# Softmax of a fused attention and feed-forward kernel, from normalised and transposed probabilities to a second, transposed score product

**Profiler page.** How to read it: one execution, slowest core, us unless ns; L and a number is a source line. 1 busy time by engine, 2 the same in 40 slices (tenths; PEclk the granted TensorE clock), 3 DMA queues, 4 the chain that set the end, 5 groups by cost and what they waited for, 6 DMA issues and landing times.

```text
span 1013.0 us, 20708 instructions
## 1 busy us (share of the span) xinstructions
PE 978.9 (97%) x7248; PEld 890.3 (88%) x7248; DVE 655.2 (65%) x1308; ACT 432.2 (43%) x1377; POOL 292.6 (29%) x197
## 2 busy tenths in 40 slices
PE   6899999999999999999998869999999999999997
PEld 6889989999999899899987649999999999999997
DVE  4687786786877867868767795444555544445443
ACT  4466666666666666666667751011111100111100
POOL 2554444444444444444444460000000000000000
PEclk7999999999999999999999989999999999999999
DMA  9442523424325234243264721111111111111111
GB/s 307 142 108 67 157 74 87 148 76 128 109 64 157 71 86 145 78 125 112 62 198 143 276 102 63 62 54 50 49 56 62 51 52 62 62 62 62 62 42 42
DMA packets 87173, 99.26 MB, mean 98 GB/s; under 512 B 12385, under 2 KB 78049, under 8 KB 86625
## 3 DMA queue, kind: packets, MB, share of 16 engines
q1 hardware_dynamic: 87136, 98.78, 31.7%
HBM read 50.50 MB, written 16.78 MB: 66 GB/s over the span
## 4 chain that ended last, share of the span: by engine, by line
PE 87%; DVE 4%; SPq 3%; DMA 2%; ACT 2%; issue 2%; POOL 0%; DVEq 0%; ACTq 0%
PE pj L564 17%; PE sc L625 15%; PE pj L726 13%; PE tb L592 10%; PE kvb L726 7%; PE sc L580 6%; PE pvb L606 5%; PE kvb L534 4%; PE kvb L530 4%; SPq L332 2%; PE pj L742 2%; PE tb L708 1%; DMA W_raw<-wq 1%; DVE Wb_lo L1008 1%; PE pj L625 1%
## 5 line engine op out<-in xcount | busy, mean ns | idle before, releaser
L466 POOL TENSOR_TENSOR prob<-prob,rinv 128x1024 f32<-128x1024 f32 x128 | 242.4, 1893 | 297.6 <-DVE rinv L1004 297.6
L791 ACT ACTIVATE prob<-sc,negmax 128x256 f32<-128x256 f32 x512 | 237.4, 477 | 161.7 <-DVE negmax L990 161.4
L990 DVE TENSOR_REDUCE negmax<-sc 128x2 f32<-128x512 f32 x256 | 164.4, 681 | 60.2 <-PE sc L580 60.2
L564 PE MATMUL pj<-xnT,W_hi 128*128 128x256 f32 x1024 | 194.4, 289 | 2.9 <-POOL W_lo L471 1.4
L564 PEld LDWEIGHTS pj<-xnT,W_hi 128*128 128x128 f32 x1024 | 158.1, 190 | 5.6 <-DVE xnT L982 2.8
L625 PE MATMUL sc<-W_hi,yhl 128*128 128x512 f32 x480 | 154.6, 398 | 0.3 <-ACT prob L791 0.3
L564 PE MATMUL pj<-xnT,W_lo 128*128 128x256 f32 x512 | 145.0, 283 | 0.0
L726 PE MATMUL pj<-Wb_hi,x2T 128*128 128x386 f32 x512 | 136.6, 342 | 0.0
L592 PE MATMUL tb<-ident,prob 128*128 128x128 f32 x1024 | 132.9, 273 | 0.0
L998 DVE COPY probT<-tb 128x512 f32<-128x512 f32 x192 | 124.7, 677 | 7.0 <-PE tb L592 6.9
L592 PEld LDWEIGHTS tb<-ident,prob 128*128 128x128 f32 x1024 | 115.2, 140 | 1.1 <-issue 0.4
(11 more groups left out here) (112 smaller groups left out, 1456.0 us busy)
## 6 DMA issues: line engine op xcount, KB each, us to landing
Qstack<-Qhl SPq DMA_DIRECT2D x384, 64.0 KB, 2.0
xb<-x SPq DMA_DIRECT2D x16, 512.0 KB, 5.6
ctxb_raw<-ctxT SPq DMA_DIRECT2D x16, 512.0 KB, 4.4
yT_scratch<-y_sb SPq DMA_DIRECT2D x64, 128.0 KB, 1.8
yraw<-yT_scratch SPq DMA_DIRECT2D x16, 512.0 KB, 4.6
x<-x SPq DMA_DIRECT2D x16, 512.0 KB, 3.3
out<-x SPq DMA_DIRECT2D x16, 512.0 KB, 2.6
Kstack<-Khl SPq DMA_DIRECT2D x192, 32.0 KB, 1.9
```

What stands on the lines that cost most here:

```text
L466: nc.gpsimd.tensor_tensor(p, p, rinv[:, s % 2, qc, :].rearrange("p (g o) -> p g o", o=1) .to_broadcast([P, G, T]), ALU.mult).then_inc(pn_o ...
L564: last = nc.tensor.matmul(pj[m % 2][:, 0:T], W1[w][:, k, m * P:(m + 1) * P], xnT[:, h, k, :], start=k == 0 and w == HI and h == HI, stop=k ...
L791: last = nc.scalar.activation(prob[:, 2 if qc else s % 2, g, :], sc[f % 2][:, i * T:(i + 1) * T], ACT.Exp, bias=negmax[:, s % 2, qc, g:g + 1],
L990: nc.vector.tensor_reduce(negmax[:, s % 2, qc, 2 * pair:2 * pair + 2], sc[f % 2][:].rearrange("p (g k) -> p g k", g=2), axis=AX.X, op=ALU.max,
```

**Starting point.**

- time, median of 3 (lowest to highest): 1015.51 us (1015.1 to 1016.6)
- span of the profiled execution: 1013.0 us, mean granted clock 0.988
- busy over the span: PE, DVE, ACT, POOL: 97%, 65%, 43%, 29%
- window 240 to 360 us (first stage), busy PE / DVE / ACT / POOL: 119.69 / 92.97 / 81.18 / 54.70 us
- window 480 to 600 us (end of the first stage), the same: 110.85 / 93.54 / 84.04 / 57.87 us
- window 600 to 660 us (start of the second stage), the same: 52.83 / 35.81 / 6.15 / 6.31 us
- chain that ended last, share of the span: PE 87%, DVE 4%
- DMA issues Qstack<-Qhl: 384 of 64.0 KB, median 2.0 us to landing

**Task.**

```python
def attn(query, key, value, Wq, bq, Wk, bk, Wv, bv, Wo, bo):
    Q = query @ Wq + bq
    K = key @ Wk + bk
    V = value @ Wv + bv
    Q = Q.reshape(B, S, NUM_KV, GROUPS, HEAD_DIM).transpose(0, 2, 3, 1, 4)   # 8 kv heads, 4 query heads each
    K = K.reshape(B, S, NUM_KV, HEAD_DIM).transpose(0, 2, 1, 3)
    V = V.reshape(B, S, NUM_KV, HEAD_DIM).transpose(0, 2, 1, 3)
    scores = einsum('bhgqd,bhkd->bhgqk', Q, K) / sqrt(HEAD_DIM)
    w = softmax(scores, axis=-1)
    y = einsum('bhgqk,bhkd->bhgqd', w, V)
    return y.transpose(0, 3, 1, 2, 4).reshape(B, S, EMBED) @ Wo + bo

x = x + tanh(g_xattn[0]) * attn(layernorm(x), ctx, ctx, ...)
x = x + tanh(g_ffn[0]) * ffn(layernorm(x), ...)     # base product, top-2 gate, low-rank experts
```

**Patch.** The probabilities are no longer transposed. A second score product (scores_t) has the keys on the output's partitions: Kstack holds the weights and Qstack streams 512 columns of two query heads. Two more stacked rows carry the negated maxima, as a high and a low part in Qstack against ones in Kstack, so the product comes out with the maximum subtracted. The maxima get there by a small transpose on VectorE, a DMA to DRAM and a DMA back into rows 96 and 97. ScalarE exponentiates 128 x 512 tiles from tb into probT and takes no sums. GpSimd adds the two chunks of keys; a product with ones gives the sums, on the partitions of the output; VectorE takes the reciprocal and multiplies when it takes the output from PSUM. Scores and maxima of a unit run one unit ahead. Queries and keys go through DRAM to the stacks in fewer, larger DMAs. At the end of the first stage two weight splits go from GpSimd to VectorE.

```diff
-            def key_stack(b, a):
-
+            def keys_out(b, a):
 
                 sp.wait_ge(klo_ok, 2 * b + a + 1)
-                for j in range(4):
-                    for quad, h in enumerate((HI, HI, LO)):
-                        sp.dma_start(Kstack[32 * quad:32 * quad + 32, 4 * a + j, :].bitcast(F32),
-                                     Khl[32 * j:32 * j + 32, h, a, :].bitcast(F32)).then_inc(ks_ld[4 * a + j], DMA)
-
-            def query_stack(b, pair, heads=range(G)):
-
+                sp.dma_start(k_dram[a], Khl[:, :, a, :].bitcast(F32)).then_inc(k_st[a], DMA)
+
+            def keys_in(b, a):
+
+                if not (isinstance(b, int) and b == 0):
+                    sp.wait_ge(st_full, E_FILLS * unit(b - 1, 4 * a + 4))
+                    sp.sem_inc(slots_read, 1)
+                sp.wait_ge(k_st[a], DMA * (b + 1))
+                for quad, h in enumerate((HI, HI, LO)):
+                    sp.dma_start(Kstack[32 * quad:32 * quad + 32, 4 * a:4 * a + 4, :].bitcast(F32),
+                                 k_dram[a][:, h, :].rearrange("(j d) t -> d j t", j=4)).then_inc(ks_ld[a], DMA)
+
+            def queries_out(b, pair):
 
                 sp.wait_ge(pj_free, pj_q(b, 2 * pair + 1) + 1)
-                for g in heads:
-                    for quad, h in enumerate((HI, LO, HI)):
-                        at = 2 * (pair % 2)
-                        sp.dma_start(Qstack[32 * quad:32 * quad + 32, at:at + 2, g, :].bitcast(F32),
-                                     Qhl[32 * g:32 * g + 32, pair % 2, h, :, :].bitcast(F32)).then_inc(qs_ld[pair % 2], DMA)
+                for m in range(2):
+                    sp.dma_start(q_dram[pair % 2, m], Qhl[:, pair % 2, :, m, :].bitcast(F32)).then_inc(q_st[pair % 2], DMA)
+
+            def queries_in(b, pair):
+
+                if not (isinstance(b, int) and b == 0 and pair < 2):
+                    sp.wait_ge(st_full, E_FILLS * (NKV * b + 2 * pair - 2))
+                    sp.sem_inc(slots_read, 1)
+                sp.wait_ge(q_st[pair % 2], 2 * DMA * (2 * b + pair // 2 + 1))
+                at = 2 * (pair % 2)
+                for quad, h in enumerate((HI, LO, HI)):
+                    sp.dma_start(Qstack[32 * quad:32 * quad + 32, at:at + 2, :, :].rearrange("p m g t -> p (m g) t").bitcast(F32),
+                                 q_dram[pair % 2][:, :, h, :].rearrange("m (g d) t -> d (m g) t", g=G))\
+                        .then_inc(qs_ld[pair % 2], DMA)
+
+            def maxima_out(b, s):
+
+                sp.wait_ge(mxt_ok, unit(b, s) + 1)
+                sp.dma_start(m_dram[s % 2], mxT[:, s % 2, :]).then_inc(m_st[s % 2], DMA)
+
+            def maxima_in(b, s):
+
+                sp.wait_ge(m_st[s % 2], DMA * (4 * b + s // 2 + 1))
+                for h in (HI, LO):
+                    sp.dma_start(Qstack[ROWS + h:ROWS + h + 1, s % AHEAD, :, :].bitcast(F32)
+                                 .rearrange("o g (c q t) -> o (g c) q t", c=2, q=4),
+                                 m_dram[s % 2].rearrange("(q i) t -> i q t", q=4)[8 * h:8 * h + 8, :, :]
+                                 .rearrange("(o i) q t -> o i q t", o=1)).then_inc(m_ld[s % 2], DMA)
...
+                    n1 = unit_after(b, s, last)
+                    if s % 2 == 0 and not (last and s == 6):
+                        pair = (1 + s // 2) % 4
+                        queries_in(b + (s == 6), pair)
+                    if s == 0:
+                        keys_in(b, 1)
+                    if s == 4 and not last:
+                        keys_in(b + 1, 0)
...
+                    if n1:
+                        maxima_out(*n1)
+                    if u1:
+                        store_y(*u1)
+                    if n1:
+                        maxima_in(*n1)
+                    if s % 2 == 1 and not (last and s > 3):
+                        pair = (2 + s // 2) % 4
+                        queries_out(b + (s > 3), pair)
+                    if s == 3 and not last:
+                        keys_out(b + 1, 0)
                     if s == 6 and not last:
-                        query_stack(b + 1, 0)
-                    if u2:
-                        store_y(*u2)
-                    if s == 0:
-                        key_stack(b, 1)
-                    if s == 4 and not last:
-                        key_stack(b + 1, 0)
+                        keys_out(b + 1, 1)
...
-            def normalise_p(b, s, qc):
-
-                pool.wait_ge(rinv_ok, 2 * unit(b, s) + qc + 1)
-                p = prob[:, 2 if qc else s % 2]
-                nc.gpsimd.tensor_tensor(p, p, rinv[:, s % 2, qc, :].rearrange("p (g o) -> p g o", o=1)
-                                        .to_broadcast([P, G, T]), ALU.mult).then_inc(pn_ok, 1)
+            def add_chunks(b, s, pair):
+
+                if pair == 0 and not (isinstance(b, int) and b == 0 and s == 0):
+                    pool.wait_ge(pv_full, unit(b, s))
+                pool.wait_ge(exp_ok, E_FILLS * unit(b, s) + 2 * pair + 2)
+                g = slice(2 * pair, 2 * pair + 2)
+                nc.gpsimd.tensor_tensor(psum_k[:, g, :], probT[:, s % 2, 0, g, :], probT[:, s % 2, 1, g, :],
+                                        ALU.add).then_inc(pk_ok, 1)
...
-            for i in (2, 3):
-                hi, lo, raw = wb_piece(i)[1]
-                pool.wait_ge(wbhi_ok[i], 1)
-                nc.gpsimd.tensor_tensor(lo, raw, hi.bitcast(F32), ALU.subtract).then_inc(wblo_ok[i], 1)
...
-                    pe.wait_ge(qs_ld[(s // 2) % 2], G * STACK * DMA * (2 * b + s // 4 + 1))
-                if f == 0:
-                    pe.wait_ge(ks_ld[s], STACK * DMA * (b + 1))
+                    pe.wait_ge(qs_ld[(s // 2) % 2], STACK * DMA * (2 * b + s // 4 + 1))
+                if f == 0 and s % 4 == 0:
+                    pe.wait_ge(ks_ld[s // 4], STACK * DMA * (b + 1))
                 if not (isinstance(b, int) and b == 0 and s == 0 and f < 2):
-                    pe.wait_ge(exp_ok, S_FILLS * unit(b, s) + f - 1)
+                    pe.wait_ge(max_ok, S_FILLS * unit(b, s) + f - 1)
                 for i in range(2):
                     last = nc.tensor.matmul(sc[f % 2][:, i * T:(i + 1) * T],
-                                            Qstack[0:STACK * DH, s % AHEAD, 2 * pair + i, qc * P:(qc + 1) * P],
-                                            Kstack[0:STACK * DH, s, :], start=True, stop=True)
+                                            Qstack[0:ROWS, s % AHEAD, 2 * pair + i, qc * P:(qc + 1) * P],
+                                            Kstack[0:ROWS, s, :], start=True, stop=True)
                 last.then_inc(s_full, 1)
 
-            def p_transpose(b, s, f):
-
-                qc, kc = f // 2, f % 2
-                pe.wait_ge(pn_ok, 2 * unit(b, s) + qc + 1)
+            def scores_t(b, s, f):
+
+                pair, kc = f // 2, f % 2
+                if f == 0:
+                    pe.wait_ge(m_ld[s % 2], 2 * DMA * (4 * b + s // 2 + 1))
                 if not (isinstance(b, int) and b == 0 and s == 0 and f < 2):
-                    pe.wait_ge(t_free[f % 2], T_FILLS // 2 * unit(b, s) + f // 2)
-                for g in range(G):
-                    last = nc.tensor.transpose(tb[f % 2][:, g * P:(g + 1) * P],
-                                               prob[:, 2 if qc else s % 2, g, kc * P:(kc + 1) * P], ident[:])
-                last.then_inc(t_full, 1)
+                    pe.wait_ge(exp_ok, E_FILLS * unit(b, s) + f - 1)
+                nc.tensor.matmul(tb[f % 2][:], Kstack[0:ROWS_M, s, kc * P:(kc + 1) * P],
+                                 Qstack[0:ROWS_M, s % AHEAD, 2 * pair:2 * pair + 2, :].rearrange("p g t -> p (g t)"),
+                                 start=True, stop=True).then_inc(st_full, 1)
 
             def pv(b, s):
 
-                for n in range(2):
-                    pe.wait_ge(t_free[n], T_FILLS // 2 * (unit(b, s) + 1))
+                pe.wait_ge(exp_ok, E_FILLS * (unit(b, s) + 1))
                 if s == 0:
                     pe.wait_ge(kv_free, KV_FILLS * (b + 1))
                 if not (isinstance(b, int) and b == 0 and s == 0):
                     pe.wait_ge(y_ok, unit(b, s))
                 for kc in range(TC):
                     for g in range(G):
-                        last = nc.tensor.matmul(pvb[DH * g:DH * (g + 1), 0:T], V[:, kc, s * DH:(s + 1) * DH],
-                                                probT[:, kc, g, :], start=kc == 0, stop=kc == TC - 1)
+                        nc.tensor.matmul(pvb[DH * g:DH * (g + 1), 0:T], V[:, kc, s * DH:(s + 1) * DH],
+                                         probT[:, s % 2, kc, g, :], start=kc == 0, stop=kc == TC - 1)
+                pe.wait_ge(pk_ok, 2 * (unit(b, s) + 1))
+                for g in range(G):
+                    last = nc.tensor.matmul(pvb[DH * g:DH * (g + 1), T:2 * T], ones[:], psum_k[:, g, :],
+                                            start=True, stop=True)
                 last.then_inc(pv_full, 1)
...
```

(244 more changed lines are left out.)

75 lines of the change are left out of this document (27 added, 48 removed).

**After the run.** Slower: a run takes 11.5% more time than it did.

The change made the kernel slower: 1132.78 us, median of 4 runs (1131.14 to 1135.73), against 1015.31 us before (1014.29 to 1016.60); the ratio is 1.115, with a 95% interval of 1.113 to 1.117. The profiled execution took 1132.4 us.

What follows compares the result with a forecast made beforehand. TensorE, busy 119.69 of 120 us in the attention stage, was taken to set the pace. Its work -10, batch waits +8, start +3 and stage end -5 summed to -4 us, so 1011 us, range 998 to 1028.

Steps and rivals of the forecast that it cites:

- the steady units should stay hidden; the maxima have some 4 us to spare, a pair of queries about 1: In steady attention units, the DRAM trips of maxima and queries end before TensorE needs them, with those margins in us.
- the strongest way to the other side: Query pairs' DRAM trips outlast two units, 1 us for each of 32, and batch waits double: about 1030 us; slower 0.33.
- a doubled batch wait of 8: Slower reciprocals double the once-a-batch wait at the transposes of x, put at +8 us for seven waits.
- the reciprocal at 0.9 us, a wait of 1.1 us a batch at the transposed x: Once a batch, VectorE's reciprocal and product delay the splits of x that TensorE needs: 1.1 us seven times, +8 us.
- TensorE's work falls by 0.15 us a unit: Per attention unit, transposes removed (1.58 us) against score products (0.93) and ones product (0.50) added; times 64, -10 us.
- +3 us at the start: The first unit's queries, keys and maxima make longer trips through DRAM before anything hides them: +3 us.
- -5 at the end of the stage: At the attention stage's end, all weight splits on VectorE avoid being held up beside GpSimd's: -5 us.

**Why the prediction was wrong.**

The prediction was 1011 us, a little faster than before, with a range up to 1028 us. Measured were 1132.8 us, 11.5% slower.

**The main cause.** The change makes TensorE's work wait for transfers and for other engines where it hardly waited before. Queries, keys and maxima now reach the stacks by a trip through DRAM, a single DMA queue issues all transfers in order, and the output's arithmetic on VectorE stands ahead of them in that line. ScalarE, too, now waits for the next batch's context before it takes the exponentials of a batch's first unit (a unit is one key/value head, a batch has 8). Five steady batches took 73.6 us longer than before: TensorE idled 63.2 us in them (0.8 before) and was busy 11.2 us longer with fewer instructions, at a mean granted clock of 0.92 (1.00 before). With the three chief waits cut (the context's splits moved behind the exponentials, the stacks filled without waiting for the queries' trip, a copy in the place of the reciprocal) the kernel took 1042.6 us, so these and the low clock that goes with them are 90.2 us of the 117.5 us lost. No single one of them is the loss: alone, the moved splits gave 21.5 us, the trip 38.4 and the reciprocal 58.5.

**Step: "the steady units should stay hidden; the maxima have some 4 us to spare, a pair of queries about 1".** This step failed for the queries; the maxima cost no wait in five steady batches of the changed kernel. The prediction gives these margins without what stands ahead of each transfer in the DMA queue. There the queries' transfer follows the store of the output, which waits for the reciprocal and the product, and two loads of maxima. One such wait reads: product at 234.89 us, the trip out from 238.09 (2.49 us), the stack from 241.46 (4.57 us), scores at 246.26, 1.75 us late. Filling the stacks without the wait for the trip took the kernel to 1094.4 us. The prediction named a trip that outlasts its units as the strongest way to the other side, a microsecond for each of 32 pairs. Here mechanism and size were right: the waits for query stacks were 31.3 us in the whole kernel, and without the trip's wait it took 38.4 us less. What was wrong is the sum: these 32 us and a doubled batch wait of 8 on 1011 us make 1051, not 1030, and neither the low clock nor the longest wait is in it. The Trainium skill (DMA: Bandwidth & Descriptors, "Anatomy of one DMA — SWDGE (gpsimd) path") gives a fixed cost of about 2.0 us to one DMA, most of it the receipt of the write, for transfers issued by GpSimd. The transfers here are issued by SyncE, and the trace bears out the same order: 256 KB to DRAM landed after 2.5 us, and 16 KB of maxima after 2.7 in a steady batch.

**What the prediction left out: the order on ScalarE.** In the changed kernel the split of the next context into its high part stands ahead of the first unit's exponentials, where two of their four fills went first before, and on the DMA queue its load stands behind the stacks. In one batch the load was issued at 301.37 us and landed at 306.44; TensorE waited 6.9 us a batch on average, the longest wait of all, and the prediction has no term for it. No changed line of the diff names the split: the exponentials move around it. With the splits behind the exponentials the waits on exponentials fell from 51.8 us in the whole kernel to 3.6. But the time fell by 21.5 us only: over five steady batches the waits for the query stacks grew from 19.3 to 27.7 us and those for the maxima from none to 9.8.

**Step: the reciprocal at 0.9 us, a wait of 1.1 us a batch at the transposed x.** The wait was 1.5 us, the size about right. The reciprocal itself was mis-sized: 1736 ns for 128 x 256, when a copy of the same tile takes 401 ns. The estimate went from four elements in 173 ns, which tell little of the cost of 256. The Trainium skill says (VectorE: DVE Perf Modes, "First, the fixed hardware budget") that the reciprocal is an iterative divide with a repeat count of 8. That it costs a multiple of a copy the trace agrees with, at 4.3 times; eight times it does not show. And the wait at the transposed x was the lesser harm: the 1.3 us between the two stand in the line to the query stacks in every unit. With a copy in its place the waits for the stacks fell from 19.3 to 6.4 us over five steady batches, and the kernel took 1074.3 us, the most that any one edit gave back.

**The clock, which has no term in the sum.** During or behind the longer waits the granted clock falls to the lower of its two levels, 1.2 of 2.4 GHz, and TensorE's next work starts at it. Three stretches of the changed kernel: a long wait, the work right behind it, and work some microseconds on. The columns are the stretch and its length, busy us (instructions) of PE, PEld, DVE, ACT and POOL, the granted clock, the DMA share and GB/s.

```profile
301.70:310.00 8.30, 1.66 (x6) 1.30 (x6) 2.22 (x3) 3.15 (x6) 1.09 (x1) 0.71 0.91 282
...
308.40:312.30 3.90, 3.90 (x16) 3.60 (x17) 2.64 (x5) 1.52 (x3) 2.55 (x2) 0.53 0.19 51
...
312.40:314.40 2.00, 2.00 (x31) 1.26 (x29) 1.38 (x3) 0.00 (x0) 0.00 (x0) 1.00 0.71 231
```

From 308.40 to 312.30 us TensorE is busy all the time at 0.53 of full speed. Over five steady batches its 2961 instructions took 348.9 us at a mean of 0.92, and 332.3 us at 0.98 in the kernel with the three waits cut: 16.6 us more, on top of the idle time. An estimate from the stretches at the lower level agrees: TensorE was busy in them for 47.8 us in the changed kernel and for 13.7 us in the other, and half of the difference is 17 us. The mean alone does not tell the cost: with the context's first half loaded ahead of the stacks it was 0.96, yet TensorE was busy 346.9 us, as nearly all of the low stretches fell on work (30.2 of 30.7 us).

**Step: TensorE's work falls by 0.15 us a unit.** Right in sign, and too small: a unit without waits takes 7.77 us, and 8.19 before. The transposed products (0.47 us for two, predicted 0.466) and the ones product (0.54, predicted 0.50) were sized well. The value product also became cheaper, 0.89 us from 1.00, and so did the first score product and the key/value projection, by some 0.1 us each, which was not foreseen. That is 0.42 us a unit, by an estimate for 40 such units some 17 us in five batches, and it was buried under the waits. The new products are not what lost the time.

**Steps: +3 us at the start, -5 at the end of the stage.** Both missed. The first value product started at 64.12 us, and at 58.60 before: 5.5 us more, with a first wait of 7.0 us on exponentials up to 59.6 us. Up to the transposes of x ahead of the five steady batches it was 28 us more (172.9 us where it was 145.1), most of it the waits of a steady batch already. The last stretch, from the last transposes of x to the second stage, took 140.8 us instead of 123.6. There the maxima stood behind the loads of the output weights and of y on the same queue (the issue of y's alone held it for 6.7 us), and TensorE waited 8.4 us for the maxima. The wait for the first feed-forward operand fell only from 8.8 to 7.5 us.

**What stays open.** With the three waits cut, the kernel is still 2.7% above the one before. Of these 28 us, 13 lie in the five steady batches, where 19.2 us of idle time are left, mostly for maxima and stacks. That they are late because they share the DMA engines with the next context and x is likely but was not tried. The other 15 us lie at the start and the end of the stage, which were not tried by themselves.

**What to carry to other kernels.**

Where TensorE is busy 99% of the time, a change that saves its work by handing operands to a DMA trip must be reckoned along the whole line of links, through every instruction that stands ahead in each in-order queue, the one that issues DMAs above all. Look at each line that moves, and at each that stays while others move around it: ask what it waits for, and what is now behind it. Expect a cut wait to uncover the next one, and count the low clock that comes with the longer waits as well as the waits.

**What the hardware showed that was not expected.**

- A reciprocal of 128 x 256 from PSUM took 1736 ns, a copy of the same tile 401 ns.
- A write of 16 KB to DRAM, issued right behind 1.5 MB of loads, landed after 6.32 us in the kernel with the splits moved; in a steady batch of the changed kernel the median of such writes was 2.7 us.
- The value product of 16 instructions took 0.89 us from start to start with the ones product behind it, 1.00 us with scores behind it. The cause was not looked for.
